# A conditioned feed-forward kernel: first halves of c by a mixing matrix, weights from stored sizes, two groups ahead

## The edit

The first four halves of c (two groups, not three) are made ahead. For these, x is multiplied with a matrix that has 32 on its diagonal and adds ones inside a sequence, which gives 32 x + sum in PSUM at once, and VectorE multiplies by the query's values; VectorE also makes the high part of these halves, and the low part of the first two. ScalarE stores the weights' absolute values (in the tiles of the last three groups of x, which are loaded later), VectorE compares them with the limit and multiplies with the weight in one pass, in two parts for w1 and w3, and ScalarE takes the sign as it copies the transposed weights from PSUM. The hidden steps start when the first part of w1 is there. In the loop ScalarE takes the next silu ahead of the high part, and VectorE the low part one step later. The two small loads of the biases move to the front of the other queue, and the warm-up works on zeros. The tile `condT_b` is split into `condT` and `b_cols`.

(Most removed lines are those of the listing above and are left out here.)

```diff
-    AHEAD = 3
+    AHEAD = 2
...
+        sizes = xo[:, NG - 3:NG].rearrange("p g t d -> p (g t d)")
+        size_of = [sizes[:, 0:STEPS * D], sizes[:, STEPS * D:2 * STEPS * D], sizes[:, 0:DC * H]]
...
+            sp.dma_start(b_rows[0:DC, :], b3.rearrange("(c p) -> c p", p=P)).then_inc(got_b, 16)
+            sp.dma_start(b_rows[DC:2 * DC, :], b2.rearrange("(c p) -> c p", p=P)).then_inc(got_b, 16)
+            load_half(0)
             sp.dma_start(W2_sb[:], W2.rearrange("(c p) n -> p c n", p=P)).then_inc(got_W2, 16)
+            load_half(1)
+            load_half(2)
...
+            for g in range(AHEAD, NG):
+                if g == NG - 3:
+                    sp.wait_ge(ternary_done, 5)
+                sp.dma_start(xo[:, g], x_v[g]).then_inc(got_group[g - AHEAD], 16)
...
             pool.wait_ge(q_ready, DC)
-            scale_by_q(0)
-            scale_by_q(1)
-            for n in range(2, NH):
+            scale_by_q(EARLY)
+            for n in range(HALVES, EARLY):
+                pool.wait_ge(early_hi_done, n + 1)
+                nc.gpsimd.tensor_tensor(half_of(c_lo, n), ct[:, n % NCT], half_of(c_hi, n).bitcast(F32),
+                                        ALU.subtract).then_inc(early_lo_done, 1)
+            lo_of_c(EARLY)
+            for n in range(EARLY + 1, NH):
                 scale_by_q(n)
-                lo_of_c(n - 2)
+                lo_of_c(n)
...
-                nc.scalar.activation(dump[:].rearrange("p a b -> p (a b)"), w_sb[:].rearrange("p a b -> p (a b)"),
+                nc.scalar.activation(size_of[k], w_sb[:].rearrange("p a b -> p (a b)"),
                                      ACT.Abs, accum_out=abs_sums[:, k:k + 1]).then_inc(abs_done, 1)
...
+            def signs_of_T13(k, part, copied):
+                act.wait_ge(part_done, 2 * k + part + 1)
+                first, whole = part * PART, HC - PART if part else PART
+                nc.scalar.activation(T13[:, :, (k * HC + first) * P:(k * HC + first + whole) * P],
+                                     w13_ps[k][part][:, :, 0:whole * P], ACT.Sign).then_inc(copied, 1)
...
             relu(0)
+            abs_sum(0, w1_sb, got_w1, 32)
+            abs_sum(1, w3_sb, got_w3, 32)
             relu(1)
+            signs_of_T13(0, 0, T1_copied)
             relu(2)
+            act.wait_ge(ternary_done, 2)
+            abs_sum(2, w2_sb, got_w2, 16)
+            signs_of_T13(1, 0, T3_copied)
             relu(3)
...
+            act.wait_ge(checked_done, 1)
+            silu_step(0)
+            signs_of_T13(0, 1, T1_copied)
+            signs_of_T13(1, 1, T3_copied)
             for m in range(NG * STEPS):
-                silu_step(m)
+                if m + 1 < NG * STEPS:
+                    silu_step(m + 1)
+                n = half_at(m, (2, 5))
                 if n is not None:
                     relu(n)
                 hi_step(m)
                 if n is not None:
                     hi_of_c(n)
                 if m == 0:
+                    signs_of_T2()
...
+            def mix_x(n):
+                pe.wait_ge(got_half[n], 16)
+                bank_of_x_free(n)
+                xT = xT_of(n)
+                for c in range(DC):
+                    for t in range(HTT):
+                        col = c * HT + t * P
+                        last = pe.matmul(xT[:, col:col + P],
+                                         xo[:, n // HALVES, n % HALVES * HTT + t, c * P:(c + 1) * P], mix[:],
+                                         start=True, stop=True)
+                last.then_inc(xT_done, 1)
...
+            pe.wait_ge(blank_ready, 1)
+            for _ in range(WARM_UP):
+                pe.matmul(bank[:, 7, :], blank[:, 0:P], blank[:], start=True, stop=True)
             pe.wait_ge(const_ready, 2)
...
+            pe.transpose(condT_ps, cond_sb[:], ident[:]).then_inc(condT_done, 1)
             pe.wait_ge(got_b, 16 * 2)
+            pe.transpose(b_cols_ps, b_rows[:], ident[0:2 * DC, 0:2 * DC]).then_inc(b_cols_done, 1)
+            pe.matmul(bank[:, 7, :], blank[:, 0:P], blank[:], start=True, stop=True)
             pe.wait_ge(got_W3, 16)
             pe.wait_ge(condT_copied, 1)
...
+            pe.wait_ge(mix_ready, 6)
+            mix_x(0)
+            mix_x(1)
+            pe.wait_ge(got_W2, 16)
+            project_c(0)
+            mix_x(2)
+            project_c(1)
+            pe.wait_ge(q_ready, DC)
             pe.wait_ge(const_ready, 4)
             sum_partitions(0)
             project_c(2)
+            sum_partitions(1)
+            transpose_w13(0, 0, w1_t)
+            mix_x(3)
+            transpose_w13(0, 1, w1_t)
+            transpose_w13(1, 0, w3_t)
             project_c(3)
+            pe.wait_ge(x1_done, EARLY - 1)
             sum_partitions(2)
...
+            pe.wait_ge(x1_done, EARLY)
+            pe.wait_ge(T1_copied, 1)
+            h1_step(0)
+            transpose_w13(1, 1, w3_t)
             pe.wait_ge(relu_done, DC * EARLY)
+            pe.wait_ge(T3_copied, 1)
+            h3_step(0)
+            pe.wait_ge(T1_copied, 3)
             h1_step(1)
+            h3_step(1)
             transpose_w2()
...
+            def scale_mixed(n):
+                dve.wait_ge(xT_done, n + 1)
+                nc.vector.tensor_tensor(by_batch(flat(x1[:, n % 2])), by_batch(xT_of(n)),
+                                        over_sequence(flat(qT[:, n])), ALU.mult).then_inc(x1_done, 1)
...
+                nc.vector.tensor_copy(half_of(c_hi, n), ct[:, n % NCT]).then_inc(early_hi_done, 1)
...
+            def above_limit(k, w_sb, w_t, cols):
                 dve.wait_ge(limit_done, k + 1)
+                nc.vector.scalar_tensor_tensor(out=flat_weight(w_t)[:, cols], in0=size_of[k][:, cols],
+                                               scalar=limits[:, k:k + 1], in1=flat_weight(w_sb)[:, cols],
+                                               op0=ALU.is_gt, op1=ALU.mult).then_inc(ternary_done, 1)
...
+            parts = [slice(0, PART * D), slice(PART * D, STEPS * D)]
+            scale_mixed(0)
+            scale_mixed(1)
+            early_hi(0)
+            scale_mixed(2)
             limit(0)
+            above_limit(0, w1_sb, w1_t, parts[0])
+            above_limit(0, w1_sb, w1_t, parts[1])
             limit(1)
+            above_limit(1, w3_sb, w3_t, parts[0])
+            scale_mixed(3)
+            early_hi(1)
+            early_lo(0)
+            early_lo(1)
+            above_limit(1, w3_sb, w3_t, parts[1])
+            check_scales(slice(0, 1), 0)
             limit(2)
+            above_limit(2, w2_sb, w2_t, slice(0, DC * H))
...
-            for m in range(NG * STEPS):
+            for m in range(NG * STEPS + 1):
                 g, j = m // STEPS, m % STEPS
+                if 0 < g < NG and j == 2:
+                    for b in range(TT // 2):
+                        residual(g - 1, b, o[b], 2 * b, 2 * b + 2, g)
+                if m < NG * STEPS:
+                    g_step(m)
...
                 if n is not None:
                     sum_sequence(n)
+                if m:
+                    lo_step(m - 1)
...
+                if m in (1, 2):
+                    early_hi(HALVES + m - 1)
                 if n is not None:
                     add_sum(n)
```

More of the change, by code:

```diff
@@ L13 @@
 P = 128
-WARM_UP = 6
+WARM_UP = 5
 BANK = 512
@@ L40, in adaln_ternary_ffn_kernel @@
     W_COUNT = float(H * D)
-    assert B == P and Q == P and HR <= HR2 and RM <= P and NG == 8 and HT % S == 0 and DC == 2 and STEPS == 6
+    assert B == P and Q == P and HR <= HR2 and RM <= P and NG == 8 and HT % S == 0 and DC == 2 and STEPS == 6 and EARLY == 4
     x_v = x.rearrange("b s d -> (b s) d").rearrange("(g t p) d -> g p t d", t=TT, p=P)
@@ L54, in adaln_ternary_ffn_kernel @@
         b_rows = sb("b_rows", [2 * DC, P], F32)
[L55 to L58, removed]
+        condT = sb("condT", [P, B], F32)
+        b_cols = sb("b_cols", [P, 2 * DC], F32)
+        b3_col = [b_cols[:, c:c + 1] for c in range(DC)]
+        b2_col = [b_cols[:, DC + c:DC + c + 1] for c in range(DC)]
         W3_sb = sb("W3_sb", [P, D], F32)
@@ L103, in adaln_ternary_ffn_kernel @@
         o_last = bank[:, 6, 0:D]
-        condT_b_ps = bank[:, 4, 0:B + 2 * DC]
+        condT_ps = bank[:, 4, 0:B]
+        b_cols_ps = bank[:, 3, 0:2 * DC]
         qT_ps = bank[:, 5, 0:DC * B].rearrange("p (c b) -> p c b", c=DC)
-        sums_ps = [bank[:, b, 0:1] for b in (4, 5, 2)]
-        w13_ps = [bank[:, 2 * k:2 * k + 2, :].bitcast(BF16) for k in (1, 2)]
+        sums_ps = [bank[:, b, 0:1] for b in (4, 5, 6)]
+        w13_ps = [[bank[:, 2 * k + part, :].bitcast(BF16)[:, 0:DC * PART * P].rearrange("p (c n) -> p c n", c=DC)
+                   for part in range(2)] for k in (1, 2)]
         w2_ps = [bank[:, 4 + b, :].bitcast(BF16) for b in range(2)]
@@ L117, in adaln_ternary_ffn_kernel @@
         got_w1, got_w3, got_w2 = sem("got_w1"), sem("got_w3"), sem("got_w2")
-        got_half = [sem(f"got_half{n}") for n in range(4)]
```

(74 more changed lines are left out.)

159 lines of the change are left out of this document (50 added, 109 removed).

## What the kernel has to compute

```python
q_emb = relu(q @ W3 + b3)
v_sum = sum(v, axis=1, keepdims=True)
c = relu(((n * v + v_sum) * q_emb[:, None, :]) @ W2 + b2)     # n = 32

def ternary_quant(w):
    s = mean(abs(w))
    return clip(round(w / s), -1.0, 1.0) * s

h1 = einsum('bsd,hd->bsh', c, ternary_quant(w1))
h3 = einsum('bsd,hd->bsh', c, ternary_quant(w3))
out = x + einsum('bsh,dh->bsd', silu(h1) * h3, ternary_quant(w2))
```

## Where the time went without the edit

| | |
|---|---|
| time, median of 2 (lowest to highest) | 184.07 us (183.44 to 184.7) |
| the profiled execution: its time, its span | 183.51 us, 181.7 us |
| TensorE matmul busy | 170.5 us (94%) |
| VectorE busy | 114.2 us (63%) |
| ScalarE busy | 91.5 us (50%) |
| GpSimd busy | 43.4 us (24%) |
| granted TensorE clock | 0.999 |

### One profiled run, no edit

The page is one execution under the profiler, slowest core; times in us unless marked ns, Lnnn a source line. Parts: engine busy times, 40 slices in busy tenths (PEclk is TensorE's granted clock), DMA queues, the critical chain, the costliest instruction groups (busy, mean ns, idle before and its releaser), DMA issues.

```text
span 181.7 us, 2493 instructions
## 1 busy us (share of the span) xinstructions
PE 170.5 (94%) x956; PEld 145.9 (80%) x956; DVE 114.2 (63%) x161; ACT 91.5 (50%) x160; POOL 43.4 (24%) x44
## 2 busy tenths in 40 slices
PE   6897897879999999999999999999999999999992
PEld 6786674668988888889888888888888888888782
DVE  0476969587557754795468745776357546566653
ACT  3136992547463644644364655464463454554540
POOL 5158980055005400504013500535020000000000
PEclk9999999999999999999999999999999999999999
DMA  5999800000000300030002100030003002100303
GB/s 174 349 351 355 262 0 0 0 0 4 0 4 0 115 4 0 0 115 0 4 0 74 42 0 4 0 115 0 4 0 115 0 0 79 42 0 0 115 0 115
DMA packets 10898, 11.09 MB, mean 61 GB/s; under 512 B 560, under 2 KB 10632, under 8 KB 10888
## 3 DMA queue, kind: packets, MB, share of 16 engines
q1 hardware_dynamic: 10592, 10.75, 18.1%
q10 hardware_dynamic: 296, 0.20, 0.3%
HBM read 6.75 MB, written 4.19 MB: 60 GB/s over the span
## 4 chain that ended last, share of the span: by engine, by line
PE 75%; issue 7%; DVE 5%; POOL 4%; ACT 4%; DMA 2%; ACTq 1%; DVEq 0%; POOLq 0%
PE bank L409 38%; PE bank L435 21%; PE bank L341 11%; PE bank L328 4%; POOL c_lo L214 2%; POOL x L209 2%; DVE gf L561 2%; DMA b_rows<-in_L_cond_b_dram 2%; ACT g_hi L293 1%; ACT w_t L256 1%; DVE xo L574 1%; DVE g_lo L568 1%; ACT silu L286 1%; PE bank L379 0%; ACT ct L247 0%
## 5 line engine op out<-in xcount | busy, mean ns | idle before, releaser
L409 PE MATMUL bank<-c_hi,T 128*128 128x512 f32 (+1 forms) x176 | 71.1, 404 | 0.7 <-issue 0.4
L409 PE MATMUL bank<-c_lo,T 128*128 128x512 f32 (+1 forms) x176 | 69.5, 395 | 0.0
L561 DVE TENSOR_TENSOR gf<-silu,bank 128x512 f32<-128x512 f32 (+1 forms) x48 | 32.9, 685 | 23.6 <-PE bank L409 19.9
L293 ACT CAST g_hi<-gf 128x512 fp32r<-128x512 f32 x40 | 24.8, 621 | 44.9 <-DVE gf L561 44.9
L568 DVE TENSOR_TENSOR g_lo<-gf,g_hi 128x512 fp32r<-128x512 f32 x40 | 33.5, 838 | 21.4 <-ACT g_hi L293 20.6
L286 ACT ACTIVATE silu<-bank,checked 128x512 f32<-128x512 f32 (+1 forms) x48 | 33.0, 687 | 22.0 <-PE bank L409 19.7
L409 PEld LDWEIGHTS bank<-c_hi,T 128*128 128x128 f32 (+1 forms) x176 | 32.8, 186 | 8.1 <-DVE T L538 0.8
L209 POOL TENSOR_TENSOR x<-y,qT 128x512 f32<-128x512 f32 x16 | 19.0, 1188 | 81.3 <-DVE y L494 74.9
L409 PEld LDWEIGHTS bank<-c_lo,T 128*128 128x128 f32 (+1 forms) x176 | 32.8, 187 | 6.2
L435 PE MATMUL bank<-T,g_hi 128*128 128x256 f32 x160 | 33.8, 290 | 0.0
L435 PE MATMUL bank<-T,g_lo 128*128 128x256 f32 x160 | 32.6, 281 | 0.0
(11 more groups left out here) (51 smaller groups left out, 72.2 us busy)
## 6 DMA issues: line engine op xcount, KB each, us to landing
out_dram<-xo SPq DMA_DIRECT2D x15, 256.0 KB, 2.2
xo<-in_x_dram SPq DMA_DIRECT2D x6, 512.0 KB, 9.6
w_sb<-in_L_ffn_w_dram SPq DMA_DIRECT2D x2, 640.0 KB
xo<-in_x_dram SPq DMA_DIRECT2D x4, 256.0 KB, 4.1
w_sb<-in_L_ffn_w_dram SPq DMA_DIRECT2D x1, 682.0 KB, 7.9
W_sb<-in_L_cond_W_dram SPq DMA_DIRECT2D x1, 256.0 KB, 3.8
out_dram<-xo SPq DMA_DIRECT2D x2, 128.0 KB, 2.1
W_sb<-in_L_cond_W_dram ACTq DMA_DIRECT2D x1, 128.0 KB, 3.1
```

What stands on the lines that cost most here:

```text
L293: nc.scalar.copy(hi, gf[rows_of(j), m % 3, :]).then_inc(g_hi_done, 1)
L409: last = pe.matmul(dst[j % 2][0:w, :], T13[:, k, col:col + w], part[:, g, k, :], start=(i == 0), stop=(i == len(passes) - 1))
L561: nc.vector.tensor_tensor(gf[r, m % 3, :], silu[r, m % 2, :], second, ALU.mult).then_inc(g_done, 1)
```

## A guess before measuring

TensorE's work bounds 40 to 172 us, so gains lie in the first 40 us: 7.5 us earlier, less 5.0 and 0.4, leaves 2.1; plus 2.0 gives 4.1 off 184.07, so 180.0 us, between 178.2 and 182.6.

## Timing with the edit

Run time went down by 3.9%.

The kernel after takes 176.41 us (median of 11 runs, 175.64 to 176.97), the kernel before 183.61 us (median of 10 runs beside it, 182.81 to 184.7). The ratio is 0.9612, with a 95% interval of 0.9588 to 0.9637: 7.2 us less. The profiled execution's span fell from 181.7 to 174.0 us, by 7.7 us.

What follows compares the result with a forecast made beforehand.

Steps and rivals of the forecast that it cites:

- The first hidden product 7.5 us earlier: Start of the kernel: following the new order by old durations, the first hidden product starts at about 19.5 us, not 26.94.
- The first projection: Start of the kernel: by the new order and old durations, the first projection starts at about 8.0 us.
- the end of the fourth: Start of the kernel: the fourth projection, the last ahead of the first hidden product, ends at about 19.2 us.
- The two moved halves at 5.0 us: Behind the first hidden product: two halves bring 1.99 us of projection and some 0.6 us of transposes each, a cost.
- Less waiting behind the first hidden product, 2.0 us: Behind the first hidden product: waits shrink from about 3.5 to about 1.5 us, as scale, signs and weights are ready earlier.
- a quarter of the transposes: Behind the first hidden product: a quarter of the transposes of w1 and w3 goes there and costs 0.4 us.
- The claim that the change neither adds to nor takes from TensorE's work: TensorE, 40 to 172 us: identity transposes become products with a mixing matrix of the same shape, so its work stays unchanged.
- The way to a slower kernel that the prediction named: ScalarE: Sign in another function table than Silu, some six reloads at 1.28 us, about 185 us; no separate chance given.
- The milder one: Start, ScalarE: its new chain of relus, absolute sums and signed copies in 15 us lags, half the gain left; no chance given.

## Looking back

### Why the prediction missed

The main cause of the 7.2 us is the start: TensorE, which is busy without a gap from 40 us to the last group in both kernels, reaches its first hidden product (the first of h1) at 18.45 us and not at 26.94 us, 8.5 us earlier, and owes 4.3 us of that to the loop. It waits 2.1 us less from there to the fourth of the steps over the hidden features, and the last group is 1.5 us shorter. The prediction had this mechanism and this direction, but half of its size (4.1 us), and its range, 178.2 to 182.6 us, did not hold 176.41 us.

No step accounts for the miss alone. The largest is a term that the sum put at nothing, the end of the loop (1.5 us); then the first hidden product was put 1.0 us too late, the moved work 0.7 us too dear and the time behind the first hidden product 0.5 us too long. Term by term, in the order of its sum:

- The first hidden product 7.5 us earlier: it was 8.5. The first projection was put at 8.0 us and came at 7.40, the end of the fourth at 19.2 and came at about 18.3. By the idle time of TensorE from its first inputs to the first hidden product, 3.2 us fell to 0.4; the rest is the earlier inputs, the two halves moved away, and some pace: until about 10 us TensorE ran at half pace in the kernel before (0.91 us from start to start for the four transposes of a half, 0.44 us later). That pace explains little of the 8.5 us: with two groups ahead put into the kernel before, the profiled execution had about the full pace from 6.3 us on, and its first projection still came at 9.63 us, against 9.59.
- The two moved halves at 5.0 us: they cost 4.3 us, as the stretch of the loop from the fourth step to the outputs of the seventh group grew from 125.39 to 129.70 us. The sum added up the lengths of merged rows (1.99 and 0.6 us), whose last matmul overlaps with the next instruction. From start to start a projection in the loop takes 1.54 us, or 1.7 with what the product behind it loses, and a set of transposes 0.4 us, so 2.2 us a half (and twice 2.59 is 5.2, not the 5.0 of the sum).
- Less waiting behind the first hidden product, 2.0 us, less 0.4 us for a quarter of the transposes: 1.6 net, measured 2.1 (12.59 to 10.52 us). The two levels were both off: the prediction had waits of 3.5 us before and 1.5 us after, and TensorE stood still for 2.6 and 0.6 us there, so the difference of 2.0 us came out by two errors that cancel.
- Missing from the sum: the end. The prediction spoke of the start alone, and the last stretch, from the outputs of the seventh group on, is 1.5 us shorter. With silu, low part and residual additions in the old order the kernel took 177.73 us, 1.3 us more than after, 1.0 us of it in that stretch, where TensorE again waited 0.45 us for the last low part. The other 0.4 us of the 1.5 are not accounted for.
- The claim that the change neither adds to nor takes from TensorE's work, since a product with the mixing matrix has the shape of a transpose, failed outright, but its error has the other sign and does not explain the miss. A mixed half takes TensorE 0.9 us from start to start, a transposed one 0.4, and the profile after has 32 records of 282 ns for four mixed halves and 48 of 273 ns for twelve transposed ones. The change adds about 1.8 us to TensorE, an estimate as 4 times 0.45, and wins all the same. That price lies inside the 8.5 us, so the term of the first hidden product came as near as 1.0 us partly by luck; lengths of merged rows in place of starts, which make each projection too dear, may have covered it, but the prediction gives no steps between 8.0 and 19.2 us, so this is not shown. The Trainium skill, in TensorE: Matmul & The Clock Gate, section Terms, at the xbus, calls the transpose mode 4 times faster for FP32. Here the two differ by a factor of 2 in records and in time, and the measurement decides.

The errors add up: 0.99, 0.69, 0.47 and 1.45 us make 3.6 us, and with the 4.1 us of the forecast that is the 7.7 us of the span.

The way to a slower kernel that the prediction named, that the function Sign would need reloads of ScalarE's table, did not come: the trace after has one table load of 1.28 us, ahead of everything, and the copies with signs take 0.81 us for 768 columns a partition. The milder one, that ScalarE with its longer list of work lags and half the gain is left, did not come either; the only wait of TensorE for such a copy is 0.2 us.

Which parts carry the gain: each part taken back from the kernel after, its time against 176.41 us.

| taken back | us | more than after | ratio to before (after: 0.9612, 0.9588 to 0.9637) |
|---|---|---|---|
| the mixing matrix (transposes, sum, 32 x + sum, scaling on GpSimd) | 180.57 | 4.2 | 0.9879, 0.9836 to 0.9921 |
| the early loads of the two biases | 179.13 | 2.7 | 0.9776, 0.9736 to 0.9816 |
| one pass over the weights in place of two | 177.82 | 1.4 | 0.9723, 0.9684 to 0.9762 |
| the order inside the loop | 177.73 | 1.3 | 0.9711, 0.9669 to 0.9752 |
| two groups ahead in place of three | 176.58 | none that can be told | 0.958, 0.9489 to 0.9671 |

The first four make 9.6 us, more than the 7.2 us in all (by the ratios, each times 183.61 us, they are 4.9, 3.0, 2.0 and 1.8 us, 11.7 in sum; the medians were not all taken beside each other, so the ratios are the fairer measure), so they are not independent: the mixing undone also let the clock fall (0.50 from 10 to 12 us), and with the biases late, the mixing ahead of the first projection ran at a lower pace too (sixteen records in 2.9 us, eight in 0.89 us at the full clock). Nor do they work alone. The mixing put into the kernel before made it slower by 1.3 us (ratio 1.0072, 1.0033 to 1.0111): its price on TensorE is paid at once, and at the half pace of the first ten microseconds (the first half takes 2.08 us mixed and 1.12 us transposed), so the first projection comes at 11.45 us and not at 9.59, while the biases and ScalarE's late sums of the weights still stand in the old order. Two groups ahead put into the kernel before made it slower by 3.6 us (1.0195, 1.015 to 1.024): with less to do, TensorE waited 2.5 us for VectorE's weights and 2.3 us for ScalarE's sums, and ran at a granted clock of 0.50 for 5 us behind the longer wait. In the kernel after the same choice is neutral: with three groups ahead, and the added halves interleaved so that nothing waits, the first hidden product comes at 23.49 us, 5.0 us later, and the time is the same within the interval of 1.7 us. So an early first hidden product is no gain in itself: what counts is how long TensorE waits in all. The prediction took the earlier first hidden product for the gain and corrected it by the work moved; that the number of groups ahead is in itself worth nothing follows from its own sum and was not said. (That it is worth nothing holds in the kernel after, and within that interval.)

Open: the earlier sums of the weights and the new order of the loads were never taken back alone. ScalarE's sum for w3 starts at 19.15 us before and at 12.38 us after, where it waits only for the load, and VectorE's passes over w3 start at 21.39 and at 14.63 us. That is the largest shift in the weights' chain, and the second pass put back (1.4 us) does not measure it, so the table misses a part of the gain that may be as large as those in it. Nor were the signs on ScalarE, the weights in two parts and the warm-up on zeros taken back alone, what the early biases bring in the kernel before was not tried, and how the 4.2 us of the mixing split up without the fall of the clock is an estimate only: 1.8 us is the clock, as two projections took 5.41 us with the mixing undone and 3.62 us at the full clock.

### What to carry to other kernels

Where TensorE is saturated from some point on, waits and late inputs ahead of that point cost about their whole length, and more where the clock suffers (two small loads on the wrong queue came 1.9 us late and cost 2.7 us), while the place of independent work there made no difference that could be told as long as TensorE never waited. Parts of such a change can pay together where one alone costs time, as the mixing (1.3 us) and the shorter list ahead (3.6 us) did. Price moved work from start to start of neighbouring rows, not by the lengths of merged rows, and price the loop's last group by itself.

### What the runs showed of the hardware

- The clock can fall with TensorE's waits. In the kernel before with two groups ahead alone, TensorE waited 1.3 and then 2.5 us between 18 and 24 us; in the second wait the granted clock fell, it was 0.50 (1.2 GHz) until 29 us, and matmuls of 512 columns came every 0.43 us in place of 0.23. In the kernel after with three groups ahead, where GpSimd's order made a projection wait 3.96 us, the clock fell in the wait and the projection took 3.78 us at 0.50. Not every wait did it: with the mixing undone in the kernel after, a wait of 2.05 us at 19 us left the clock at 1.00, while it was 0.50 from 10 to 12 us behind waits of 1.07 and 0.25 us. The Trainium skill, in TensorE: Matmul & The Clock Gate, Part 1: The HAM clock gate, section What's actually happening, says that the default state is throttled and activity releases it. These traces agree in that each fall came in or behind a wait, and that the kernel before began at half pace.
- The granted clock of 1.00 that the views print for the first microseconds is no measurement there. In the kernel before the record of the clock begins at 10.5 us, and ahead of it four fp32 transposes took 0.91 us from start to start in place of 0.44; in the kernel after it begins at 4.8 us.
- In these traces an fp32 matmul of 128 columns leaves two records and takes TensorE twice as long as an fp32 transpose of the same tile: 0.9 against 0.4 us for the four tiles of a half.
- Sign ran on ScalarE between Silu, Relu, Abs and Copy with no table load of its own: one load of 1.28 us in the whole trace of the kernel after.
- Work of GpSimd beside VectorE's passes over the weights took longer. In the trace before, GpSimd's scaling took 2.55 us beside the pass over w1 at 17.99 us, and 1.05 us away from such passes; its low part of c took 2.79 us beside the pass over w3 at 22.79 us, and 1.27 us at 13.60 and at 20.67 us. VectorE's pass over w3 took 2.48 us there, and the one over w1, of the same size, 1.81 us. In the kernel after GpSimd is idle from 3 to 26 us, and each pass over 768 columns took 1.0 us.
